# Twenty dense tiles instead of 24, 8-bit masks, x1 rows in sorted order, and a later start of VectorE's sorted rows

**Profile.** One profiled execution on the slowest core, in us unless ns is written; L12 is line 12 of the kernel. 1 busy time (PEld: TensorE's weight loads), 2 busy tenths in 40 slices (PEclk: granted clock), 3 DMA queues, 4 the chain that ended last, 5 costly groups with the idle time before them and its releaser, 6 DMA issues. The chain is left out here.

```text
span 2133.0 us, 54786 instructions
## 1 busy us (share of the span) xinstructions
PE 1944.2 (91%) x21419; PEld 1655.2 (78%) x21419; DVE 1334.3 (63%) x5303; ACT 1002.5 (47%) x1397; POOL 688.0 (32%) x475
## 2 busy tenths in 40 slices
PE   6899999999999999996699994876899989999798
PEld 5668888888888888884588883665787868878677
DVE  6575676566667656763243444887767657676565
ACT  6793544444354444453255533655443434444343
POOL 0000000000000000004200003788888877888684
PEclk9989999999999999997799997898999999999899
DMA  7446876876677687695388853444333333343332
GB/s 268 150 173 250 288 266 223 302 257 245 242 285 270 224 290 261 253 341 202 123 301 296 296 154 97 107 115 119 95 86 80 98 89 86 85 97 75 86 78 57
DMA packets 142815, 395.10 MB, mean 185 GB/s; under 512 B 23698, under 2 KB 96724, under 8 KB 109876
## 3 DMA queue, kind: packets, MB, share of 16 engines
q1 hardware_dynamic: 117220, 336.61, 44.7%
q0 software_dynamic: 25424, 56.42, 11.6%
HBM read 353.51 MB, written 39.45 MB: 184 GB/s over the span
## 5 line engine op out<-in xcount | busy, mean ns | idle before, releaser
L902 PE MATMUL banks<-HV,adjT 128*128 128x257 f16 x8192 | 979.7, 280 | 42.7 <-issue 37.6
L902 PEld LDWEIGHTS banks<-HV,adjT 128*128 128x128 f16 x8192 | 810.9, 100 | 195.1 <-issue 48.7
L1541 PE MATMUL banks<-Vp,adjp 128*128 128x257 f16 x3072 | 605.1, 279 | 94.0 <-DVE Vn L1353 54.9
L1541 PE MATMUL banks<-Vn,adjn 128*128 128x257 f16 x3072 | 605.0, 278 | 8.4 <-issue 8.3
L1182 POOL DMA_INDIRECT gat<-h_of_layer,rec x383 | 559.0, 1460 | 133.8 <-issue 111.1
L410 ACT ACTIVATE adj_f<-adj_i 128x2048 f16<-128x2048 int32 x256 | 474.2, 1899 | 4.1 <-DMA adj_i<-in_adj 4.1
L1541 PEld LDWEIGHTS banks<-Vp,adjp 128*128 128x128 f16 x3072 | 302.2, 99 | 149.3 <-DVE adjp L1393 48.8
L1217 ACT ACTIVATE adjn<-h1bc,nh 128x512 bf16<-128x512 f32 x384 | 253.7, 715 | 273.8 <-PE banks L1541 213.8
L1541 PEld LDWEIGHTS banks<-Vn,adjn 128*128 128x128 f16 x3072 | 304.1, 99 | 63.9 <-issue 14.4
L399 POOL DMA_INDIRECT sorted_lists<-rec,rank x40 | 39.2, 980 | 885.0 <-DVE rank L824 873.1
L475 ACT ACTIVATE std<-mv,eps 128x1 f32<-128x1 f32 x64 | 19.0, 296 | 408.2 <-DVE mv L639 396.1
(11 more groups left out here) (155 smaller groups left out, 1329.1 us busy)
## 6 DMA issues: line engine op xcount, KB each, us to landing
adj_i<-in_adj SPq DMA_DIRECT2D x256, 1024.0 KB
h_of_layer<-hh SPq DMA_DIRECT2D x64, 129.0 KB, 3.6
hs<-h_of_layer SPq DMA_DIRECT2D x64, 129.0 KB
xt<-in_x SPq DMA_DIRECT2D x64, 128.0 KB, 5.1
packed_adj<-pk SPq DMA_DIRECT2D x64, 128.0 KB, 5.1
x_after_layer<-x SPq DMA_DIRECT2D x64, 128.0 KB, 3.5
HV<-in_x SPq DMA_DIRECT2D x7, 1024.0 KB, 11.7
gat<-h_of_layer,rec POOLq DMA_INDIRECT x383
```

What stands on the lines that cost most here:

```text
L902: last = nc.tensor.matmul(acc[b][:, 0:DV], adjT_h[:, b, jb, :], V0[:, jb, s, 0:DV], start=(jb == 0 and s == 0), stop=(jb == T - 1 and s == 1))
L1541: mm = nc.tensor.matmul(bank[2 * i + part][:, 0:DV], m[:, i * P:(i + 1) * P], V[:, j, s, 0:DV], start=(j == 0 and s == 0), stop=(j == T - ...
```

**Timings so far.**

- median of three runs: 2126.7 us
- the profiled execution: 2134.87 us (span 2133.0 us, granted clock 0.943)
- TensorE matmul busy: 1944.2 us (91%)
- VectorE busy: 1334.3 us (63%)
- ScalarE busy: 1002.5 us (47%)
- GpSimd busy: 688.0 us (32%)
- gathers, calls of `gat`: 383, from 1306.9 to 2097.1 us
- chain of waits, share of the span: GpSimd 14%, TensorE 13%, issue 4%, VectorE 3%, DMA 2%

**Task.**

```python
# x (8192, 256) f32, adj (8192, 8192) int32
h = jnp.maximum(_layernorm(x), 0.0)
Wh = h @ W
e = (Wh @ a[:256])[:, None] + (Wh @ a[256:])[None, :]
e = jnp.where(adj == 0, -1e9, e)
x = x + leaky_relu(softmax(e, axis=1) @ Wh, 0.2)
h = jnp.maximum(_layernorm(x), 0.0)
e = leaky_relu((h @ a1[:256]) + (h @ a1[256:]).T, 0.01)
x = x + softmax(jnp.where(adj > 0, e, -9e15), axis=1) @ h
```

**Change tried.**

- `ND` is 20 instead of 24: five dense groups, and 44 sorted tiles. By the kernel's own `slot_counts` the number of gathers becomes 420 instead of 383, and that of output scatters 44 instead of 40.
- The masks and the converted adjacency are 8-bit floats instead of 16-bit. A 16-bit word holds two neighbouring mask bytes, so eight instructions with pair constants unpack what sixteen did, and the instructions that build the two masks of layer 1 go over half as many 16-bit elements.
- x1 of the sorted tiles is no longer stored to the output in layer 0. At the end of layer 0 GpSimd loads those tiles and scatters them by rank to a tensor in sorted order. In layer 1 ScalarE's queue loads a sorted tile into `sout`, VectorE multiplies, divides and adds in one instruction, and GpSimd's output scatter writes without adding. `sout` has four buffers instead of two.
- `h` of layer 1 is loaded through eight buffers instead of four.
- `rows_by` is shifted by `HEAD = 3` chunks: VectorE adds no gathered row in the first chunks of the first group. GpSimd's gathers are issued under the same conditions as before.
- Some waits are followed by an increment of a semaphore that nothing waits for.

```diff
-ND = 24
+ND = 20
@@ layer 0
-            adj_f = sb("adj_f", [P, 2, N], f16)
-            adjT = sb("adjT", [P, 2, T, P], u16)
-            adjT_h = adjT[:, :, :, :].bitcast(f16)
+            adj_f = sb("adj_f", [P, 2, N], f8)
+            adjT = sb("adjT", [P, 2, T, P // 2], u16)
+            adjT_h = adjT[:, :, :, :].bitcast(f8)
...
-                    if off == SPARSE:
-                        sp.dma_start(out_v[:, bass.ds(t + off, 1), :].rearrange("p o n -> p (o n)"),
-                                     x1[:, b, :]).then_inc(x1_out[b], 16)
...
+                for b in range(NX):
+                    pool.wait_ge(x1_out[b], 16 * (NS // NX))
+
+                def order_rows(m):
+                    pool.wait_ge(xs_in[m % SH], 16 * (m // SH + 1))
+                    pool.indirect_dma_start(x1s_d, bass.IndirectOffsetOnAxis(ap=rank[:, m:m + 1], axis=0),
+                                            HV[:, T + m % SH, 0:D], None).then_inc(xs_out[m % SH], 16)
+
+                for m in range(NS):
+                    if m >= SH:
+                        pool.wait_ge(xs_out[m % SH], 16 * (m // SH))
+                    pool.dma_start(HV[:, T + m % SH, 0:D], x1_d[SP0 + m, :, :]).then_inc(xs_in[m % SH], 16)
+                    if m >= 2:
+                        order_rows(m - 2)
+                order_rows(NS - 2)
+                order_rows(NS - 1)
+                for i in range(SH):
+                    pool.wait_ge(xs_out[i], 16 * (NS // SH))
...
-                    for k in range(BITS):
+                    for k in range(HALF):
                         dst = adjT[:, b, :, k * WPB:(k + 1) * WPB]
-                        if k <= 14:
-                            i = nc.vector.tensor_scalar(dst, words, 1 << k, 14 - k, ALU.bitwise_and,
+                        if k <= 6:
+                            i = nc.vector.tensor_scalar(dst, words, PAIR << k, 6 - k, ALU.bitwise_and,
                                                         ALU.logical_shift_left)
...
@@ layer 1
-        HS = 4
+        HS = 8
+        HEAD = 3.0
+        NOUT = 4
...
-        pace = [FIRST * min(n, NC) + max(0, n - NC) for n in range(C)]
+        pace = [max(0.0, FIRST * min(n, NC) + max(0, n - NC) - HEAD) for n in range(C)]
...
-            adjp = sb("adjp", [P, 2, UB * CB, GC], u16)
+            adjp = sb("adjp", [P, 2, UB * CB, GC // 2], u16)
-            adjn = sb("adjn", [P, 2, CB, GC], u16)
+            adjn = sb("adjn", [P, 2, CB, GC // 2], u16)
-            adjn_b = adjn[:, :, :, :].bitcast(bf16)
+            adjn_b = adjn[:, :, :, :].bitcast(f8e5)
...
                     pool.indirect_dma_start(
                         out, bass.IndirectOffsetOnAxis(ap=rec[:, m, OWN:OWN + 1], axis=0),
-                        sout[:, m % 2, :], None, compute_op=ALU.add).then_inc(so_out[m % 2], 16)
+                        sout[:, m % NOUT, :], None).then_inc(so_out[m % NOUT], 16)
...
-                def tile_out(m):
-
-                    act.wait_ge(srd_ready, m + 1)
-                    if m >= 2:
-                        act.wait_ge(so_out[m % 2], m // 2 * 16)
-                    nc.scalar.activation(sout[:, m % 2, :], sacc[:, m % 2, 0, 0:D], ACT.Copy,
-                                         scale=srd[:, m % 2:m % 2 + 1]).then_inc(so_ready, 1)
-
+                def load_rows(m):
+
+                    if m >= NOUT:
+                        act.wait_ge(so_out[m % NOUT], m // NOUT * 16)
+                    act.dma_start(sout[:, m % NOUT, :], x1s_d[m * P:(m + 1) * P, :]).then_inc(x1s_in[m % NOUT], 16)
...
-                    for k in range(BITS):
+                    for k in range(HALF):
                         dst = adjp[:, c // UB % 2, :, :].rearrange("p t (g i) -> p t g i", g=G)\
                             [:, :, :, k * WPB:(k + 1) * WPB]
...
+                def add_x1(m):
+                    dve.wait_ge(srd_ready, m + 1)
+                    dve.wait_ge(x1s_in[m % NOUT], 16 * (m // NOUT + 1))
+                    nc.vector.scalar_tensor_tensor(sout[:, m % NOUT, :], sacc[:, m % 2, 0, 0:D],
+                                                   srd[:, m % 2:m % 2 + 1], sout[:, m % NOUT, :],
+                                                   ALU.mult, ALU.add).then_inc(so_ready, 1)
...
+                        if m and s == min(4, slots[m] - 1):
+                            add_x1(m - 1)
...
                         pe.wait_ge(pos_ready, n + 1)
+                        pe.sem_inc(masks_seen, 1)
...
-    pack_w[rows, rows % 8] = 2.0 ** (rows // 8)
+    pack_w[rows, rows // 2 % 8] = 2.0 ** (rows // 16 + 8 * (rows % 2))
```

More of the change, by code:

```diff
@@ L53, in two_layer_graph_attention @@
     f32, f16 = mybir.dt.float32, mybir.dt.float16
-    bf16, u16, i32 = mybir.dt.bfloat16, mybir.dt.uint16, mybir.dt.int32
+    u16, i32 = mybir.dt.uint16, mybir.dt.int32
+    f8, f8e5 = mybir.dt.float8e4, mybir.dt.float8e5
     ALU = mybir.AluOpType
@@ L68, in two_layer_graph_attention @@
     WPB = P // BITS
+    HALF = BITS // 2
+    PAIR = 0x0101
     ROW = D + 2
@@ L107, in two_layer_graph_attention @@
     h1_d = nc.dram_tensor("h1_row", (T, P), f32).ap()
+    x1s_d = nc.dram_tensor("x_after_layer0_sorted", (NS * P, D), f32).ap()
     x_v = x.rearrange("(t p) d -> p t d", p=P)
@@ L238, in two_layer_graph_attention @@
             conv_done = sem("conv_done")
+            quarters_seen = sem("quarters_seen")
+            quarters_due = sem("quarters_due")
+            masks_due = sem("masks_due")
+            keys_due = sem("keys_due")
             pack_done = sem("pack_done")
@@ L271, in two_layer_graph_attention @@
             x1_out = [sem(f"x1_out{i}") for i in range(NX)]
+            xs_in = [sem(f"xs_in{i}") for i in range(SH)]
+            xs_out = [sem(f"xs_out{i}") for i in range(SH)]
             hh_out = [sem(f"hh_out{i}") for i in range(NX)]
@@ L277, in two_layer_graph_attention @@
             SPARSE, DENSE = SP0, -NS
-            def stored(n):
-                return 32 * min(n, NS // NX) + 16 * max(0, n - NS // NX)
             CONVERTS = list(range(T - 2 * Q * 4 - 4, T - 4, 4))
@@ L381, in _ @@
                 for b in range(NX):
-                    sp.wait_ge(x1_out[b], stored(T // NX))
+                    sp.wait_ge(x1_out[b], 16 * (T // NX))
                     sp.wait_ge(hh_out[b], 16 * (T // NX))
@@ L409, in convert @@
                             act.wait_ge(pack_done, t - 1)
+                        act.sem_inc(quarters_seen, 1)
                         nc.scalar.activation(adj_f[:, b, q * QC:(q + 1) * QC], adj_i[:, q, :],
-                                             ACT.Copy).then_inc(conv_done, 1)
+                                             ACT.Copy, saturate=False).then_inc(conv_done, 1)
                 def roots(c):
@@ L574, in take_packed @@
                     words = pk[:, pb, :].rearrange("p (t w) -> p t w", w=WPB)
-                    for k in range(BITS):
+                    for k in range(HALF):
                         dst = adjT[:, b, :, k * WPB:(k + 1) * WPB]
-                        if k <= 14:
-                            i = nc.vector.tensor_scalar(dst, words, 1 << k, 14 - k, ALU.bitwise_and,
+                        if k <= 6:
+                            i = nc.vector.tensor_scalar(dst, words, PAIR << k, 6 - k, ALU.bitwise_and,
                                                         ALU.logical_shift_left)
                         else:
-                            i = nc.vector.tensor_scalar(dst, words, 1 << k, k - 14, ALU.bitwise_and,
+                            i = nc.vector.tensor_scalar(dst, words, PAIR << k, k - 6, ALU.bitwise_and,
                                                         ALU.logical_shift_right)
@@ L768, in counts @@
                     return (16 * ((t + 1) // NPK) or None, 16 * ((t - 1) // NX + 1),
-                            stored((t - 1) // NX) or None, 3 * (t - 1) or None, offset(t - 2))
+                            16 * ((t - 1) // NX) or None, 3 * (t - 1) or None, offset(t - 2))
                 def body(k, off, lists):
@@ L774, in body @@
                         step(k * UN + j, j, k * 16 + 16 * ((j + 1) // NPK),
-                             k * 16 + 16 * (done + 1), k * 32 + 32 * done,
+                             k * 16 + 16 * (done + 1), k * 16 + 16 * done,
                              k * 3 * UN + 3 * (j - 1), off, lists=lists,
@@ L856, in pack @@
                         pe.wait_ge(conv_done, t * Q + q + 1)
+                        pe.sem_inc(quarters_due, 1)
                         for jb in range(q * QB, (q + 1) * QB):
@@ L867, in keys @@
                         pe.wait_ge(keys_used, t - 1)
+                    pe.sem_inc(keys_due, 1)
                     nc.tensor.matmul(kps[b][:, :], ones[:, :], keypos[:, :], start=True, stop=False)
@@ L897, in aggregate @@
                         pe.wait_ge(ysb_ready, t - 1)
+                    pe.sem_inc(masks_due, 1)
                     for jb in range(T):
@@ L987, in ended @@
                 return NS
```

(60 more changed lines are left out.)

**Outcome.** The kernel takes 2166.18 us with the change (median of 10 runs, 2158.03 to 2185.49), against 2126.65 us before, beside which it was measured (10 runs, 2112.98 to 2138.88). The ratio is 1.02, with a 95% interval from 1.0159 to 1.024: about 2% slower. The profiled execution has a span of 2169.2 us, at a granted clock of 0.911 against 0.943.

What follows compares the result with a forecast made beforehand. TensorE bounds layer 0, GpSimd's gather queue layer 1 (740 us against 814, dense work 586). Net -74 + 15 = about -59 us, 7 us allowed for the tail: 52 us below 2126.7, so 2075 us, range 2025 to 2135.

Steps and rivals of the forecast that it cites:

- four more tiles with keys: Layer 0: these tiles and the ordering of x1 by 44 loads and 44 scatters add 15 us together.
- quoted as a risk: Layer 0, 1000 to 1100 us: sorted lists are scattered, TensorE busy only 71 us; such a stretch can cost more.
- The excess of a gather: Layer 1: mean 1.46 over median 0.965 us is GpSimd held by VectorE's mask operations; halved work gives 1.14 us.
- GpSimd's queue: Layer 1: 420 gathers at 1.14 + 0.30 us are 605 us; 44 plain scatters at 1.4 + 0.3 are 75 us.
- Waits of that queue: Layer 1: GpSimd's waits stay 45 us, plus 15 us because rows begin three chunks late.
- Above the 586 us of dense work, so gathers still bind: Layer 1: GpSimd's queue, 740 us against 814, exceeds five dense groups' 586 us and so sets the end.
- 74 us off it by its gathers: Layer 1: the change takes GpSimd's queue from 814 to 740 us, a term of -74 us.
- The late start of rows: Layer 1: rows beginning three chunks late add 15 us of waits to GpSimd's queue.
- The strongest way to slower: Layer 1: gather excess is the queue's own and stays; queue 909 us, kernel about 2235 us; slower by over 1% 0.14.

**Why the prediction was wrong.**

The main cause of the outcome: when GpSimd issues indirect DMAs back to back, about 1.25 us apart, TensorE pauses between matmuls that wait for nothing, and after the change GpSimd does so for longer stretches. Inside layer 1's dense chunks 201.5 us were lost after the change, in pauses and in the lower clock beside them, and 45.1 us before. That took more than the 16 chunks saved, 114 us. In layer 0 the time of TensorE's two tiles around the scatters of the sorted lists grew by 14.2 us, from 82.2 to 96.4. With a write of 320 elements after each gather, which keeps starts 1.59 us apart, the pauses over 245 ns fell from 153 to 0 us, though the kernel, now held by its slower gathers, took 2152.0 us. With a write of 64 elements, 1.375 us apart, they fell to 103 us and the kernel took 2133.6 us. With the layer 0 scatters spaced by 320 elements it took 2134.8 us instead of 2166.2. And with half of VectorE's mask work left out of the kernel before, nothing else changed, the loss inside chunks rose from 45.1 to 112.7 us and the time from 2123.2 to 2151.2 us.

Point by point:

- Layer 0, forecast 15 us for four more tiles with keys and for the ordering of x1: it grew by 25.6 us in the profiled runs. The tiles with keys account for about 11 (18.6 us on average against 15.9). The ordering of x1, 88 DMAs of GpSimd, left TensorE's tiles at 15.9 to 16.4 us and cost about 1 us. Some 14 us are the two tiles around the scatters of the lists, 96.4 us instead of 82.2, where 44 scatters from 1051 to 1106 us stand in place of 40 from 979 to 1029 us. The slow stretch there, 71 us of TensorE in 100 and a clock of 0.80, was quoted as a risk, but not asked for its cause; spacing those scatters, and nothing else, brought the two tiles to 33 us.
- The excess of a gather is VectorE's mask work: right in the main. Leaving half of the mask work out of the kernel before cut the mean gather from 1.46 to 1.13 us, and doubling that of the changed kernel raised it from 1.14 to 1.31. That the mean came to 1.144 us where 1.14 was forecast is in part luck. Half of an excess of 0.495 us over the median gives 1.21 us, and no working for 1.14 was given; and VectorE stood idle during more of the gathers, 185 of 420 against 108 of 383. By the Trainium skill, "SBUF — State Buffer", section "Who interferes with whom", VectorE in a two-port mode and GpSimd exclude each other for whole instructions. In which mode an instruction ran no trace here shows; the traces agree in that gathers that overlap no VectorE instruction took 0.95 us and the others 1.66 us before the change.
- GpSimd's queue, forecast 680 us of gathers and scatters with their issue: 480.3 + 122.1 + 49.0 + 11.6 = 663 us. Right in size; the plain scatters were 1.11 us each where 1.4 was forecast.
- Waits of that queue, forecast 45 us, and 15 more for the late start of VectorE's gathered rows: 90.9 and 35.0 us for row additions and 34.2 us for finished tiles, 160 us in all, all of them waits for VectorE. VectorE takes the additions in one order with its work for TensorE's chunks; that a slower TensorE is what held it is argued from this order.
- "Above the 586 us of dense work, so gathers still bind": this is the step that failed. It took dense work and gathers as independent, with the longer one setting the end, and gave the dense work nothing but its matmuls. Closer gathers slow the dense work. TensorE was at the five dense groups for 809 us, 201.5 of them lost inside chunks and 41.4 between chunks, and GpSimd waited in turn for row additions that came late. The chain of waits is 25% TensorE and 4% GpSimd, against 13% and 14% before. So layer 1 took 8 us longer, where the forecast took 74 us off it by its gathers.
- The late start of rows, three chunks, was forecast to cost 15 us. With it alone undone the kernel took 2187.4 us (2168.6 to 2199.5), so it cost nothing that could be seen.
- The strongest way to slower that was named is a gather excess that stays. It didn't stay; the kernel got slower by another way, for which the forecast had no term.

What is lost is not DMA bandwidth or traffic as far as the traces show: in 1515 to 1545 us, with 36 matmuls, the DMA engines are busy 0.40 at 107 GB/s, while in 50 us of layer 0 with the scatters spaced 581 matmuls ran beside 0.82 and 286 GB/s. The scatters of layer 0, 13.5 KB each, slow TensorE as gathers of 129 KB do. It isn't the late arrival of instructions either, as far as the packets tell: on the queue that fetches them (16 KiB each, in the dense chunks about one for every 128 pairs of weight load and matmul) they took 0.98 us in the median before and 1.02 after, and between 1514.7 and 1559.7 us, with the slow stretch in it, there is none. The Trainium skill, "Runtime: NRT & Kernel Launch", section "Instruction fetch mechanics", says that each sequencer refills itself in blocks of 16 KiB, 256 instructions, over a DMA queue of its own; the size and the spacing of the packets agree.

Two things stay open. By what path the issue of indirect DMAs reaches TensorE, no run here shows. And the pattern that does harm is only narrowed down. With the mask work of the changed kernel doubled, as many gathers follow another within 1.3 us as before the change (0.51 against 0.49), and yet 177 us are lost against 45. What differs is how long GpSimd keeps it up: the time inside chunks with seven or more indirect DMAs started in the last 10 us is 104 us before the change, 315 us after it and 252 us with the mask work doubled. That is read from the traces and not from an experiment of its own. The spacing of gathers and that of layer 0's scatters weren't tried together.

**What to carry to other kernels.**

Look at how matmuls follow each other where they wait for nothing, beside GpSimd's timeline, before relieving what holds GpSimd back: a hold that looks like waste may be what spaces its indirect DMAs. Here a write of 64 elements between two gathers was worth about 30 us, and so was one of 320 elements between two scatters of layer 0; 320 elements between gathers were too many, worth 14 us. Where two engines nearly balance, the saving is not the difference of two sums; ask first whether the faster one slows the other.

**What the runs showed of the hardware.**

Indirect DMAs 1.25 us apart brought TensorE to 36 matmuls in 30 us and to 126 in 50 us; 1.6 us apart they left it at 581 in 50 us. Gathers of 129 KB and scatters of 13.5 KB did it alike, it came with 16-bit and with 8-bit weights (31 matmuls in 12 us before the change, at 1733 us), and the granted clock was 0.57 and 0.55 in the first two stretches, against 1.00 in the undisturbed ones. In layer 1 of the eight kernels traced, pauses came to at most 0.6 us in all the time with up to four indirect DMAs started in the last 10 us. 8-bit weights made neither weight loads nor matmuls faster: a load took 100 ns in either kernel's layer 0, and a tile of it 15.9 us.
